# Second head's cached keys read from pages turned in advance, in an attention and LoRA kernel

### What is the reference?

```python
B, S, HID = (8, 128, 512); D, HQ, HK = (128, 32, 8); PAGES, PSIZE, NPP = (64, 32, 16)
q = _rope(_rmsnorm(x @ Wq.T), pos); k = _rope(_rmsnorm(x @ Wk.T), pos); v = x @ Wv.T
kc = k_cache[block_table].reshape(bsz, L, HK, D)      # L = 512 cached keys of a batch
vc = v_cache[block_table].reshape(bsz, L, HK, D)
k_all = concatenate([kc, k], axis=1); v_all = concatenate([vc, v], axis=1)
scores = einsum('bqhd,bkhd->bhqk', q, k_all) * SCALE  # four query heads per key head
probs = softmax(where(valid, scores, -1e30))
x = x + einsum('bhqk,bkhd->bqhd', probs, v_all).reshape(bsz, seqlen, HQ * D) @ Wo.T
x = x + base(x) + 2 * lora_of_two_experts(x)          # second layer
```

### Which lines change?

Head 1 (the second head) now reads turned pages from kT, like the heads after it, and no step of it gathers and turns its own keys. The 64 pages of head 1 are turned in four groups of 16 pages, each with four transposes, one copy by ScalarE and one store. Group 0 is loaded early and turned before the first scores; group c (1 to 3) is turned at the end of step c - 1, in half of the bank pair of the scores of odd heads; group 0 uses the bank of the key and value projections. The tiles that hold an eighth of a head's pages now share memory with the larger tiles of these groups, and the gate tile shares memory with m2. The schedule of the pages of the heads from the third on stays.

```diff
@@ -90,8 +90,9 @@
 for n in range(B, (HK - 1) * B + 2):
     WO_AT[n + 1] = [n]
 RING = 3
-TURNED = 2
+TURNED = 1
 KG = TURNED * B
+NATURAL = B
 TPAGES = PAGES // B
 TT = TPAGES * PSIZE // P
 AHEAD = 3
@@ -120,8 +121,10 @@
         wo_hi, wo_lo = sb("wo_hi", [P, 2, REP * HID], F32R), sb("wo_lo", [P, 2, REP * HID], F32R)
         xsplit = nc.dram_tensor("xsplit", (B, P, 2, KC * S), F32).ap()
         kv_raw = sb("kv_raw", [P, 2, CT, 2 * D])
-        k_nat = sb("k_nat", [P, TT, D])
-        k_turned = sb("k_turned", [P, TPAGES, PSIZE])
+        head1_natural = sb("k_natural", [P, KC, D])
+        head1_turned = sb("k_turned", [P, KC * P])
+        k_nat = head1_natural[:, 0:TT, :]
+        k_turned = head1_turned[:, 0:TT * P].rearrange("p (n s) -> p n s", s=PSIZE)
         kT = nc.dram_tensor("kT", (HK * PAGES, D, PSIZE), F32).ap()
         y = sb("y", [P, B, HID])
         mask = sb("mask", [P, B, KEYS], BF16)
@@ -169,7 +172,7 @@
         ge = sb("ge", [P, B])
         gs = sb("gs", [P, B])
         gw = sb("gw", [P, 2, B])
-        gate = sb("gate", [P, 2, B, E])
+        gate = m2[:].rearrange("p h d -> p (h d)")[:, 0:2 * B * E].rearrange("p (i b e) -> p i b e", i=2, b=B)
 
         ident = cst[:, C_IDENT:C_IDENT + P]
 
@@ -222,6 +225,8 @@
         s_knat, s_kstored = sem("natural_keys_landed"), [sem("turned_keys_even_stored"), sem("turned_keys_odd_stored")]
         s_keys = [sem("key_pages_even_landed"), sem("key_pages_odd_landed")]
         pe_nat, a_nat = sem("pe_nat"), sem("a_nat")
+        s_first, s_kfirst = sem("head_1_natural_keys_landed"), sem("head_1_turned_keys_stored")
+        pe_first, a_first = sem("pe_first"), sem("a_first")
 
 
 
@@ -274,12 +279,15 @@
 
         def wait_stored(eng, h, tiles):
 
-            eng.wait_ge(s_kstored[h % 2], 16 * (B * ((h - TURNED) // 2) + tiles))
+            if h == 1:
+                eng.wait_ge(s_kfirst, 16 * HB)
+            else:
+                eng.wait_ge(s_kstored[h % 2], 16 * (B * ((h - 2) // 2) + tiles))
 
         def naturals(s):
 
             n = s + AHEAD
-            return n if KG - B <= n < (HK - 1) * B else None
+            return n if NATURAL <= n < (HK - 1) * B else None
 
         def key_cols(g):
             return kv_raw[:, g % 2, :, 0:D]
@@ -298,6 +306,9 @@
 
         def turned_bank(s, unit):
             return ps_w[:, [unit in users for users in banks(s)].index(True), :]
+
+        def head1_bank(c):
+            return bank("KV") if c == 0 else ps_s[:, 1, 0, :]
 
         def new_keys_bank():
             return ps_s[:, 1, 1, 512 - S:512]
@@ -462,18 +473,34 @@
                 n = naturals(s)
                 if n is None:
                     return
-                if n > KG - B:
-                    sp.wait_ge(pe_nat, n - (KG - B))
+                if n == NATURAL:
+                    sp.wait_ge(pe_first, HB)
+                else:
+                    sp.wait_ge(pe_nat, n - NATURAL)
                 row = (n + B) * TPAGES * PSIZE
-                sp.dma_start(k_nat[:], kv[row:row + TT * P, 0:D].rearrange("(t p) d -> p t d", t=TT)).then_inc(s_knat, 16)
+                sp.dma_start(k_nat, kv[row:row + TT * P, 0:D].rearrange("(t p) d -> p t d", t=TT)).then_inc(s_knat, 16)
 
             def keep_keys(s):
                 n = naturals(s)
                 if n is None:
                     return
-                sp.wait_ge(a_nat, n - (KG - B) + 1)
+                sp.wait_ge(a_nat, n - NATURAL + 1)
                 page = (n + B) * TPAGES
-                sp.dma_start(kT[page:page + TPAGES].rearrange("n d s -> d n s"), k_turned[:]).then_inc(s_kstored[(n // B + 1) % 2], 16)
+                sp.dma_start(kT[page:page + TPAGES].rearrange("n d s -> d n s"), k_turned).then_inc(s_kstored[(n // B + 1) % 2], 16)
+
+            def head1_keys(c):
+
+                if c > 0:
+                    sp.wait_ge(pe_first, c)
+                row = PAGES * PSIZE + c * KC * P
+                sp.dma_start(head1_natural[:], kv[row:row + KC * P, 0:D].rearrange("(t p) d -> p t d", p=P)).then_inc(s_first, 16)
+
+            def keep_head1_keys(c):
+
+                sp.wait_ge(a_first, c + 1)
+                page = PAGES + c * KC * PPT
+                sp.dma_start(kT[page:page + KC * PPT].rearrange("n d s -> d n s"),
+                             head1_turned[:].rearrange("p (n s) -> p n s", s=PSIZE)).then_inc(s_kfirst, 16)
 
             def key_pages(g):
 
@@ -501,6 +528,7 @@
                 first_queries(k)
             x_transposed(1)
             sp.dma_start(nw[:].rearrange("p h d -> p (h d)"), normw[:, :]).then_inc(s_nw, 16)
+            head1_keys(0)
             wait_kv(sp, 0)
             x_transposed(2)
             sp.dma_start(kpos_stage, kpos[:, :]).then_inc(s_kpos, 16)
@@ -513,6 +541,10 @@
                     keep_x(2)
                     keep_x(3)
                     natural_x(0)
+                if s < HB:
+                    keep_head1_keys(s)
+                if s + 1 < HB:
+                    head1_keys(s + 1)
                 if s > 0:
                     keep_keys(s - 1)
                 natural_keys(s)
@@ -750,10 +782,18 @@
                 n = naturals(s)
                 if n is None:
                     return
-                act.wait_ge(pe_nat, n - (KG - B) + 1)
-                if n > KG - B:
+                act.wait_ge(pe_nat, n - NATURAL + 1)
+                if n == NATURAL:
+                    act.wait_ge(s_kfirst, 16 * HB)
+                else:
                     wait_stored(act, (n - 1) // B + 1, (n - 1) % B + 1)
-                nc.scalar.activation(k_turned[:].rearrange("p n s -> p (n s)"), naturals_bank(), ACT.Copy).then_inc(a_nat, 1)
+                nc.scalar.activation(k_turned.rearrange("p n s -> p (n s)"), naturals_bank(), ACT.Copy).then_inc(a_nat, 1)
+
+            def head1_keys(c):
+                act.wait_ge(pe_first, c + 1)
+                if c > 0:
+                    act.wait_ge(s_kfirst, 16 * c)
+                nc.scalar.activation(head1_turned[:], head1_bank(c), ACT.Copy).then_inc(a_first, 1)
 
             def new_keys(g):
                 wait(act, pe_ktn, g)
@@ -811,6 +852,7 @@
                 probs(0, 2)
                 probs(0, 3)
                 new_probs(0)
+                head1_keys(1)
                 first_wo_split(0)
                 first_wo_split(1)
 
@@ -1440,7 +1484,7 @@
 
             def project_keys_values(g):
                 if g == 2:
-                    wait(pe, a_kv, 1)
+                    pe.wait_ge(a_first, 1)
                 elif g > 2:
                     wait_bank(pe, g - 2, "KV")
 
@@ -1475,16 +1519,28 @@
                 n = naturals(s)
                 if n is None:
                     return
-                pe.wait_ge(s_knat, 16 * (n - (KG - B) + 1))
+                pe.wait_ge(s_knat, 16 * (n - NATURAL + 1))
                 wait(pe, d_max, s, 4)
                 for t in range(TT):
                     last = nc.tensor.transpose(naturals_bank()[:, t * P:(t + 1) * P], k_nat[:, t, :], ident)
                 last.then_inc(pe_nat, 1)
 
+            def turn_head1_keys(c):
+                pe.wait_ge(s_first, 16 * (c + 1))
+                if c == 0:
+                    wait(pe, a_kv, 1)
+                else:
+                    wait(pe, d_max, c - 1, 4)
+                for t in range(KC):
+                    last = nc.tensor.transpose(head1_bank(c)[:, t * P:(t + 1) * P], head1_natural[:, t, :], ident)
+                last.then_inc(pe_first, 1)
+
             def scores(s, h):
 
+                if h == 1 and 0 < s < HB:
+                    pe.wait_ge(a_first, s + 1)
                 if h == 1 and s > 0 and naturals(s - 1) is not None:
-                    pe.wait_ge(a_nat, naturals(s - 1) - (KG - B) + 1)
+                    pe.wait_ge(a_nat, naturals(s - 1) - NATURAL + 1)
                 if h == 0:
                     wait(pe, d_qt, s)
                     wait(pe, d_ktc, s)
@@ -1530,6 +1586,7 @@
                 turn_probs(0, 2)
                 turn_probs(0, 3)
                 turn_new_probs(0)
+                turn_head1_keys(1)
 
             def step(s):
                 g1, g2 = s + 1, s + 2
@@ -1586,6 +1643,8 @@
                         turn_cached_keys(g1)
                     turn_new_keys(g1)
                 turn_natural_keys(s)
+                if s + 1 < HB:
+                    turn_head1_keys(s + 1)
                 for unit in ("QT", "KTC", "KTN"):
                     turn_x(s, unit)
                 half_layer(s, "KV")
@@ -1608,6 +1667,7 @@
             turn_cached_keys(0)
             turn_queries(0)
             turn_new_keys(0)
+            turn_head1_keys(0)
             first_step()
             for s in range(1, G + 1):
                 step(s)
```

### Where does the old version spend its time?

The page is one execution under the profiler, slowest core; times in us unless marked ns, Lnnn a source line. Parts: engine busy times, 40 slices in busy tenths (PEclk is TensorE's granted clock), DMA queues, the critical chain, the costliest instruction groups (busy, mean ns, idle before and its releaser), DMA issues.

```text
span 1143.3 us, 23543 instructions
## 1 busy us (share of the span) xinstructions
PE 1133.6 (99%) x6864; PEld 1020.0 (89%) x6864; DVE 930.8 (81%) x1883; ACT 934.4 (82%) x1880; POOL 769.4 (67%) x833
## 2 busy tenths in 40 slices
PE   8999999999999999999999999999999999999998
PEld 7788988989989989999998998998999889899997
DVE  7988888787888888888888888888888887887756
ACT  6888888888888888888888888888888888888741
POOL 5766776766776776777777677677677767777600
PEclk9999999999999999999999999999999999999999
DMA  7524334234344334434434433443443433232001
GB/s 247 156 72 136 121 107 116 71 103 118 81 100 112 95 85 112 107 74 111 112 77 104 111 94 86 112 108 73 111 112 75 105 97 85 64 84 56 13 1 74
DMA packets 227279, 110.92 MB, mean 97 GB/s; under 512 B 170064, under 2 KB 202704, under 8 KB 227024
## 3 DMA queue, kind: packets, MB, share of 16 engines
q1 hardware_dynamic: 217648, 88.30, 29.6%
q0 software_dynamic: 9216, 20.99, 6.7%
q10 hardware_dynamic: 288, 0.13, 0.0%
HBM read 96.74 MB, written 12.58 MB: 96 GB/s over the span
## 4 chain that ended last, share of the span: by engine, by line
PE 94%; DVE 3%; ACT 1%; issue 1%; DMA 0%; POOL 0%; ACTq 0%; DVEq 0%; POOLq 0%
PE ps_s L1497 19%; PE ps_w L373 19%; PE ps_w L374 19%; PE ps_w L375 19%; PE ps_w L1508 9%; PE ps_w L1464 2%; PE ps_w L1517 2%; PE ps_s L1405 1%; PE ps_s L1481 1%; PE ps_s L1439 1%; PE ps_w L1471 1%; DVE m L1026 0%; ACT ps L765 0%; DVE y L1330 0%; DVE pt_lo L950 0%
## 5 line engine op out<-in xcount | busy, mean ns | idle before, releaser
L771 ACT ACTIVATE ps<-ps,recip 128x640 f32<-128x640 f32 x256 | 212.8, 832 | 65.9 <-DVE recip L1062 65.9
L950 DVE TENSOR_TENSOR pt_lo<-ps_w,pt_hi 128x512 fp32r<-128x512 f32 x322 | 204.5, 684 | 74.9 <-ACT pt_hi L776 72.8
L574 POOL DMA_INDIRECT kv_raw<-kv,rows x192 | 189.0, 984 | 69.3 <-issue 47.4
L765 ACT ACTIVATE ps<-ps,negmax 128x640 f32<-128x640 f32 x256 | 214.3, 837 | 25.5 <-DVE negmax L1055 21.6
L1055 DVE CUSTOM_DVE_ANT_0 ps<-ps_s,mask 128x640 f32<-128x640 f32 x256 | 209.5, 819 | 5.2 <-PE ps_s L1497 1.4
L776 ACT ACTIVATE pt_hi<-ps_w 128x512 fp32r<-128x512 f32 x256 | 139.1, 607 | 40.2 <-PE ps_w L1508 40.2
L373 PE MATMUL ps_w<-w_hi,xt_hi 128*128 128x512 f32 (+1 forms) x496 | 171.7, 346 | 0.0
L375 PE MATMUL ps_w<-w_hi,xt_lo 128*128 128x512 f32 (+1 forms) x496 | 167.2, 337 | 0.0
L374 PE MATMUL ps_w<-w_lo,xt_hi 128*128 128x512 f32 (+1 forms) x496 | 167.0, 337 | 0.0
L592 POOL TENSOR_TENSOR rot<-u,cos 128x640 f32<-128x640 f32 x63 | 101.1, 1605 | 65.6 <-DVE u L1077 65.6
L610 POOL TENSOR_TENSOR rot<-rot,m 128x320 f32<-128x320 f32 x126 | 108.1, 880 | 50.1 <-DVE m L1026 49.8
(11 more groups left out here) (192 smaller groups left out, 2686.3 us busy)
## 6 DMA issues: line engine op xcount, KB each, us to landing
xt_hi<-xsplit SPq DMA_DIRECT2D x56, 256.0 KB, 2.9
xt_lo<-xsplit SPq DMA_DIRECT2D x56, 256.0 KB, 3.5
kv_raw<-kT SPq DMA_DIRECT2D x768, 16.0 KB, 1.7
w_raw<-wqkv SPq DMA_DIRECT2D x56, 192.0 KB, 4.2
wo_raw<-wo SPq DMA_DIRECT2D x56, 128.0 KB, 3.9
k_nat<-kv SPq DMA_DIRECT2D x48, 128.0 KB, 4.1
kT<-k_turned SPq DMA_DIRECT2D x48, 128.0 KB, 4.0
kv_raw<-kv,rows POOLq DMA_INDIRECT x256
```

The source lines that it names most:

```text
L574: pool.indirect_dma_start(kv_raw[:, g % 2, t, D:2 * D], None, halves_of_rows, bass.IndirectOffsetOnAxis(rows[:, g % B, t:t + 1], 0)).then_ ...
L765: nc.scalar.activation(ps[:, h, :], ps[:, h, :], ACT.Exp, bias=negmax[:, s % 2, h:h + 1], scale=-1.0, accum_out=rowsum[:, s % 2, h:h + 1]) ...
L771: nc.scalar.activation(ps[:, h, :], ps[:, h, :], ACT.Copy, scale=recip[:, s % 2, h:h + 1]).then_inc(a_norm, 1)
L950: return nc.vector.tensor_tensor(out_ap, full, hi.bitcast(F32), ALU.subtract)
```

### How fast was the old version?

| what | before |
|---|---|
| time, median of 3 | 1145.06 us (1145.01 to 1146.08) |
| profiled execution, its time and its span | 1145.04 us, span 1143.3 us |
| TensorE (PE) busy | 1133.6 us, 99% |
| ScalarE (ACT) busy | 934.4 us, 82% |
| VectorE (DVE) busy | 930.8 us, 81% |
| GpSimd (POOL) busy | 769.4 us, 67% |
| chain that ended last | PE 94%, DVE 3%, ACT 1% |
| mean DMA rate | 97 GB/s |

### Did it help?

New time over old: 1.0063, so slower.

The kernel with the change took 1152.16 us (1150.15 to 1152.69, six runs) against 1144.80 us before (six runs): a ratio of 1.0063, 95% interval 1.0053 to 1.0073. It is 7.4 us slower. The profiled execution spans 1150.8 us.

The account below looks back on a forecast made before the run. The prediction took TensorE to bound the kernel and summed a 5 us wait plus 1.2 us of slower matmuls less a 2.2 us gain to +4 us: 1148.8 us, range 1145.8 to 1152.5.

Parts of the forecast that it names:

- TensorE bounds the kernel: Whole kernel: TensorE is busy 99% of the span, so its instructions are the time and its unabsorbed waits lengthen it.
- The gain on paper of 2.2 us: TensorE's key transposes: eight groups fewer save 3.5 us, three of four new groups cost 1.3 us, the first is free.
- The second group's load lands near 41 us, and TensorE waits about 5 us: Step 1's start: load issued at about 35.3 us at the earliest, wanted at 36.15 us, so about 5 us of waiting.
- Slower matmuls behind that wait, 1.2 us: Step 1's scores: six pairs of score matmuls take 0.73 us instead of 0.53 after the wait, another 1.2 us.
- a little would come back: First two steps: a little of the loss may return as TensorE's small waits there shrink; no size given.
- Later groups are loaded a whole step ahead and should not wait: Groups of head 1's pages after the second: their loads come early enough, so no waiting is added.
- The sum: Whole kernel: 5 us wait plus 1.2 us slower matmuls less 2.2 us gain, +4 us.
- The rival by which the load would land by 38 us: Second group's load in step 0: lands by 38 us, wait 2 us, time about 1144.5 us; no separate chance given.

### Why was the prediction right about the direction and the first wait, and what it missed?

**The main cause.** The change is 7.4 us slower because two loads of keys land after TensorE, which does its work in order, needs them. The load of the second group of head 1's pages made TensorE wait 5.76 us near 36 us; the load of a later head's keys made it wait 2.62 us near 162 us. Both are late by their place in SyncE's issue order. With both places mended and all else as in the change, the kernel took 1141.90 us against 1144.66 us before, 10.3 us less than the changed one.

**TensorE bounds the kernel: right.** It is busy 99% of the span before and after, and the two new waits moved all later steps; only 1.1 us of the first came back, within step 1.

**The gain on paper of 2.2 us: right in kind, a little low.** Eight times four transposes gone were predicted at 3.5 us, and the steps show 8 x 0.43 us. Three new groups were predicted at 1.3 us; with both loads in time the first scores of step 7 start only 0.79 us later than before. The rest is 2.69 us in the trace, 2.8 us in the medians.

**The second group's load lands near 41 us, and TensorE waits about 5 us: right.** It landed at 41.4 us and the wait was 5.76 us. SyncE issued it at 34.60 us, behind four loads of x and the first group's store. The forecast had the issue at 35.3 us at the earliest and 5.7 us from there to landing; it was 34.60 us and 6.8 us, two small misses that cancel. With the store and this load issued ahead of the loads of x, the load at 24.08 us, and nothing else changed, it cost no wait, and the kernel took 1144.58 us. With only the store put behind it, the wait was 2.34 us shorter and 3.42 us remained: the store and the place behind x each have a share, and the doubled size alone is no cause.

**Slower matmuls behind that wait, 1.2 us: right in size, in part by luck, and taken back.** Six pairs of score matmuls took 42.20 to 45.14, 2.94 us. Before the change the same stretch, 36.15 to 37.98, took 1.83 us. The granted clock was 0.57 from 41.40 to 45.20 us and 1.00 behind it, so it passed from the 1.2 GHz to the 2.4 GHz level. The Trainium skill, "TensorE: Matmul & The Clock Gate", Part 1, says the same of an idle TensorE: the low clock is the default and activity lifts it. The forecast was six pairs at 0.20 us each, a difference of two durations; by their starts the pairs lie 0.53 us apart at the low level and 0.29 us at the high one, which is 0.24 us, and the last of the six ran at the high level again. The prediction allowed that a little would come back, and 1.1 us did: the transposes of the probabilities in step 1 took 45.91 to 48.25 before, with a wait inside, and 53.07 to 54.32 after, without. The first place costs 5.9 us net.

**"Later groups are loaded a whole step ahead and should not wait": true of the third and fourth group, but the sum stops there, and this is its step that failed.** It looked at the loads of the groups only and put at nothing what SyncE has to issue once head 1 reads turned pages: 16 small page loads in each of steps 6 and 7, which it did not issue there before. They take SyncE 10.02 us. They start late, at 148.70 us, because the two output weight pieces ahead of them hold SyncE for 12.38 us, until VectorE has split an earlier piece. So step 7's load of a later head's keys is issued at 160.19 us, where TensorE is ready for it at 162.1 us, and lands at 164.7 us. The wait is 2.62 us and the clock behind it 0.51 for 2.9 us; step 7 takes 20.92 us instead of 16.83 us with both loads in time, which is 4.1 us that the sum did not have. With the page loads issued ahead of the weight pieces, and nothing else changed, that wait vanished and the kernel took 1148.74 us.

**The sum.** Predicted was +5 + 1.2 - 2.2 = +4 us, near 1148.8 us. In the trace it was +5.9 for the first place, +4.1 for the second and -2.7 for the transposes, +7.3 us; the span grew by 7.5 us. With the page loads of steps 6 and 7 put ahead of the weight pieces, which leaves the first place only, the kernel took 1148.74 us, what was forecast. That the changed kernel's 1152.16 us lies below 1152.5 us, the top of the range forecast, is luck: the range was wide enough for a loss of 4.1 us that no term of the sum stood for.

**The rival by which the load would land by 38 us** fell with the landing at 41.4 us.

### What carries over to other kernels?

When a queue in program order gets new transfers, follow every later transfer of the same queue, not only the new ones: the second loss here fell on a load that was there before the change. A piece of work that is moved ahead needs its data ahead too; that a load may start (its buffer was free at 21 us) is worth nothing while it stands behind others. And a short issue that first waits for another engine (12.38 us here) was better put behind those that need not wait: that gave 3.4 us.

### What did the runs show of the hardware?

- The issue of one load by SyncE is not of constant length: a load of one group's 256 KB took 0.43 us at 5.87 us, and 0.43 us at 33.61 us right behind the four loads of x; behind these loads and the store it took 3.25 us at 34.60 us, and behind the store at 24.08 us it took 5.29 us in one kernel and 3.67 us in another. Where the load took 0.43 us at 33.61 us, the load of weights two places behind it took 3.77 us. What limits it was not tried.
- Small page loads are dear at the issuer: 16 loads of 16 KB took SyncE 9.4 to 11.4 us, 0.6 to 0.7 us each with the reading of the page numbers.
- The wait before the same two transposes was 2.62 us in one kernel, with the granted clock at 0.51 in the 2.9 us behind it, and 2.00 and 2.13 us in two others, with a clock of 1.00 behind it. So step 7 was 4.1 us longer in the first than with both loads in time, and 2.2 us longer (160.59 - 141.55 - 16.83) in the kernel whose second group was loaded early. Of that kernel's ten executions two took 1146.3 and 1146.5 us at a mean clock of 0.997, the other eight 1144.0 to 1145.3 us at 0.999 or 1.00, so the slow stretch may come in some executions and not in others; no trace shows it in that kernel.
